# The feed-forward down projection of a decoder layer: three fp16 passes in place of fp32 matmuls

**Profiler page.** One profiled execution on the slowest core, in us unless ns is written; L12 is line 12 of the kernel. 1 busy time (PEld: TensorE's weight loads), 2 busy tenths in 40 slices (PEclk: granted clock), 3 DMA queues, 4 the chain that ended last, 5 costly groups with the idle time before them and its releaser, 6 DMA issues. The chain is left out here.

```text
span 1191.9 us, 28654 instructions
## 1 busy us (share of the span) xinstructions
PE 1064.8 (89%) x8018; PEld 594.3 (50%) x8018; DVE 935.3 (78%) x2146; ACT 640.5 (54%) x1405; POOL 663.8 (56%) x1223
## 2 busy tenths in 40 slices
PE   2988888874998999999999999999979999999984
PEld 1455444443444545544544544544435566566653
DVE  4888888973777877878878878878848889889882
ACT  1677777751666766766767767766741122212211
POOL 2777777746665676676666666666201342432342
PEclk9999999986999999999999999999989999999998
DMA  2111111211223121111121121111130011011101
GB/s 71 40 58 53 53 53 53 62 55 38 82 74 93 52 55 49 51 56 48 52 56 47 52 56 48 51 53 43 33 98 18 18 36 54 18 54 54 36 18 35
DMA packets 78916, 60.27 MB, mean 51 GB/s; under 512 B 14736, under 2 KB 77584, under 8 KB 78864
## 3 DMA queue, kind: packets, MB, share of 16 engines
q1 hardware_dynamic: 78864, 59.63, 17.2%
HBM read 34.15 MB, written 12.58 MB: 39 GB/s over the span
## 5 line engine op out<-in xcount | busy, mean ns | idle before, releaser
L1155 DVE TENSOR_REDUCE b_rowmax<-b_psS 128x2 f32<-128x512 f32 x512 | 340.4, 685 | 117.1 <-PE b_psS L915 115.0
L1087 ACT ACTIVATE b_prob<-b_psT 128x512 f32<-128x512 f32 x512 | 298.6, 598 | 93.2 <-PE b_psT L947 91.2
L1286 POOL TENSOR_SCALAR b_qbd<-b_dense,w_headmask 96x256 f16<-96x256 f16 x512 | 239.8, 487 | 107.6 <-DMA b_dense<-b_parts 107.6
L915 PE MATMUL b_psS<-b_dense,b_qbd 96*128 96x256 f16 x1024 | 200.3, 277 | 12.4 <-POOL b_qbd L1286 10.7
L947 PE MATMUL b_psT<-b_qbd,b_dense 97*128 97x512 f16 x512 | 195.4, 382 | 1.1 <-DMA b_qbd<-b_shiftT 1.1
L1641 POOL TENSOR_TENSOR c_h<-c_h,c_key 128x512 f32<-128x512 f32 x64 | 79.2, 1270 | 201.2 <-DVE c_key L1590 201.2
L961 PE MATMUL b_psO<-b_prob,b_vaug 128*32 128x256 f32 x2048 | 163.6, 391 | 0.2 <-ACT b_prob L1087 0.2
L1515 ACT ACTIVATE c_th<-c_psG 128x512 f32<-128x512 f32 x64 | 38.2, 597 | 206.4 <-PE c_psG L1458 206.4
L915 PEld LDWEIGHTS b_psS<-b_dense,b_qbd 96*128 96x128 f16 x1024 | 79.5, 98 | 106.2 <-issue 65.2
L1469 PE MATMUL c_psD<-w_wd,c_h 128*128 128x256 f32 x512 | 116.5, 387 | 9.0 <-POOL c_h L1641 9.0
L733 POOL TENSOR_SCALAR a_kbd<-a_qkT,a_headmask 128x256 f32<-128x256 f32 x256 | 116.9, 478 | 0.0
(11 more groups left out here) (144 smaller groups left out, 1808.8 us busy)
## 6 DMA issues: line engine op xcount, KB each, us to landing
b_dense<-b_parts SPq DMA_DIRECT2D x384, 32.0 KB, 1.9
a_xin<-in_x_dram SPq DMA_DIRECT2D x32, 128.0 KB, 2.1
a_xres<-in_x_dram SPq DMA_DIRECT2D x32, 128.0 KB, 2.0
x_dram<-w_a_xout SPq DMA_DIRECT2D x32, 128.0 KB, 1.9
w_b_xin<-x_dram SPq DMA_DIRECT2D x32, 128.0 KB, 2.1
w_b_cin<-in_ctx_dram SPq DMA_DIRECT2D x32, 128.0 KB, 2.1
b_xres<-x_dram SPq DMA_DIRECT2D x32, 128.0 KB, 2.0
x_dram<-w_b_xout SPq DMA_DIRECT2D x32, 128.0 KB, 1.9
```

Source lines behind the costliest of these rows:

```text
L915: mm = pe.matmul(psS[h % 2][:, tt, :], qbd[0:96, t.k, b, g, hh, tt * P:tt * P + P], dense[0:96, t.k, b, g, 1, :], start=True, stop=True)
L1087: act.activation(prob[:, c // 2, c % 2, :, :], psT[c % 2][:, :, :], ACT.Exp, scale=SCALE_B).then_inc(s_exp, 1)
L1155: nc.vector.tensor_reduce(rowmax[:, b, h // 4, h % 4, :], psS[h % 2][:, :, :], AX.X, ALU.max).then_inc(s_max, 1)
L1286: ins = nc.gpsimd.tensor_scalar(qbd[0:96, t.k, b, g, hh, :], dense[0:96, t.k, b, g, 0, :], W["headmask"][0:96, hh:hh + 1], 1.0, ALU.mult, ...
```

**Timings so far.**

| what | value |
|---|---|
| time, median of 3 | 1194.51 us |
| span of the profiled execution | 1191.9 us |
| busy: PE, DVE, ACT, POOL | 89%, 78%, 54%, 56% |
| feed-forward part in the profiled execution | from 877 us to the end |
| six gate and six up matmuls of one group (fp16, 512 columns), from start to start | 2.59 us (1048.68 to 1051.27) |
| idle before down matmuls, whole span: PE, PE weight loads | 9.0 us, 9.8 us |
| VectorE, one 128x2048 mask comparison | 2.29 us |
| GpSimd idle before the mask products, whole span | 201.2 us |

**Reference program.**

```python
def _sparsify_2to4(h):
    B, S, I = h.shape
    g = h.reshape(B, S, I // 4, 4)
    a = jnp.abs(g)
    _, idx = jax.lax.top_k(a, 2)
    pos = jnp.arange(4)
    mask = (pos == idx[..., 0:1]) | (pos == idx[..., 1:2])
    return (g * mask.astype(g.dtype)).reshape(B, S, I)
h = jax.nn.silu(jnp.einsum('bsh,hi->bsi', x, w_gate)) * jnp.einsum('bsh,hi->bsi', x, w_up)   # w_gate, w_up (256, 1024)
h_sparse = _sparsify_2to4(h)
return jnp.einsum('bsi,ih->bsh', h_sparse, w_down)                                         # w_down (1024, 256)
...
x = _layernorm(x + _L0_ffn_ref(x, L0_ffn_w_gate, L0_ffn_w_up, L0_ffn_w_down), axis=-1)
```

**Patch.** The masked values and the down weights are each split into a high fp16 part and the remainder in fp16, and each fp32 matmul becomes three fp16 matmuls (high by high, high by low, low by high). The weights are split once, at the start of the part, by ScalarE and VectorE. The masked values are split per group of 128x512: ScalarE rounds the high part (high_hidden), GpSimd subtracts it from the masked value (low_hidden). The hidden values are scaled by 2^-9 in the multiplication that makes them, and the scale is taken out again in the residual sum. The mask products signal per group, and one semaphore falls away.

```diff
--- before.py
+++ after.py
@@ -24,6 +24,7 @@
 SCALE_B = 8 ** -0.5
 EPS = 1e-5
 WSCALE = 64.0
+HSCALE = 2.0 ** -9
 ROUND = 12582912.0
 
 
@@ -1357,12 +1358,14 @@
 
         gparts = sb("gparts", [P, 2, 2, 4, 2, P], F16)
         uparts = sb("uparts", [P, 2, 2, 4, 2, P], F16)
+        dparts = sb("dparts", [P, 2, 2, 4, T], F16)
         xin = W["c_xin"]
         xres = sb("xres", [P, 2, NC, T], F32)
         xT = sb("xT", [P, 2, 2, 2, TOK], F16)
         th = sb("th", [P, 2, TOK], F32)
         sg = sb("sg", [P, 2, TOK], F32)
         h = sb("h", [P, 2, 2, 4, TOK], F32)
+        hparts = sb("hparts", [P, 2, 2, 4, TOK], F16)
         key = sb("key", [P, 4, TOK], F32)
         top = sb("top", [P, 2, TOK], F32)
         low = sb("low", [P, 2, TOK], F32)
@@ -1383,8 +1386,9 @@
         s_xt, s_xh, s_xT = sem("xt"), sem("xh"), sem("xT")
         s_wh, s_wl = sem("wh"), sem("wl")
         s_g, s_u, s_th, s_sg, s_h = sem("g"), sem("u"), sem("th"), sem("sg"), sem("h")
-        s_key, s_top, s_low = sem("key"), sem("top"), sem("low")
+        s_key, s_low = sem("key"), sem("low")
         s_t2, s_thr, s_mask, s_hm = sem("t2"), sem("thr"), sem("mask"), sem("hm")
+        s_hh, s_hl = sem("hh"), sem("hl")
         s_D, s_z, s_bn, s_mv = sem("D"), sem("z"), sem("bn"), sem("mv")
         s_ve, s_rs, s_mr, s_nm, s_y = sem("ve"), sem("rs"), sem("mr"), sem("nm"), sem("y")
         s_out = pair("out")
@@ -1460,15 +1464,18 @@
                     mm.then_inc(done, 1)
 
             def down(t, blk):
-                pe.wait_ge(s_hm, 2 * t.n + blk + 1)
+                pe.wait_ge(s_hl, 8 * t.n + 4 * blk + 4)
                 if blk == 0 and t.since(1):
                     pe.wait_ge(s_z, 4 * t.n)
+                if not t.since(1):
+                    pe.wait_ge(s_wl, 10)
                 for c in range(NC):
                     for j in range(4):
-
-                        mm = pe.matmul(psD[c // 2][:, c % 2, :], h[:, t.k, blk, j, c * P:c * P + P], wd[:, blk, j, :],
-                                       start=(blk == 0 and j == 0 and c % 2 == 0), stop=(blk == 1 and j == 3),
-                                       skip_group_check=True)
+                        for hp, wp in ((0, 0), (0, 1), (1, 0)):
+                            mm = pe.matmul(psD[c // 2][:, c % 2, :], hparts[:, hp, blk, j, c * P:c * P + P],
+                                           dparts[:, wp, blk, j, :],
+                                           start=(blk == 0 and j == 0 and c % 2 == 0 and hp == wp),
+                                           stop=(blk == 1 and j == 3 and hp == 1), skip_group_check=True)
                 mm.then_inc(s_D, 1)
 
             def body(it):
@@ -1497,6 +1504,17 @@
 
             high_weights(0)
 
+            def high_down():
+                for b in range(2):
+                    act.activation(dparts[:, 0, b, :, :], wd[:, b, :, :], ACT.Copy, scale=WSCALE).then_inc(s_wh, 1)
+
+            def high_hidden(t, blk, j):
+                n = 8 * t.n + 4 * blk + j
+                act.wait_ge(s_hm, n + 1)
+                if j == 0 and t.since(1):
+                    act.wait_ge(s_D, 2 * (t.n - 1) + blk + 1)
+                act.activation(hparts[:, 0, blk, j, :], h[:, t.k, blk, j, :], ACT.Copy).then_inc(s_hh, 1)
+
             def copy_turned(t):
                 for a in range(2):
                     act.wait_ge(s_xt, 2 * t.n + a + 1)
@@ -1514,6 +1532,11 @@
                                 act.wait_ge(s_sg, n - 1)
                             act.activation(th[:, j % 2, :], psG[j % 2][:, :], ACT.Tanh,
                                            scale=0.5 / WSCALE).then_inc(s_th, 1)
+                            if it.at(-1).there():
+                                high_hidden(it.at(-1), blk, j)
+                    elif it.at(-1).there():
+                        for j in range(4):
+                            high_hidden(it.at(-1), blk, j)
                     if blk == 1 and it.at(-2).there():
                         t = it.at(-2)
                         act.wait_ge(s_nm, t.n + 1)
@@ -1528,6 +1551,7 @@
                 if it.hi < 0:
                     for j in range(1, 4):
                         high_weights(j)
+                    high_down()
 
             run(act, body)
 
@@ -1558,8 +1582,9 @@
                 dve.wait_ge(s_sg, n + 1)
                 dve.wait_ge(s_u, n + 1)
                 if j == 0 and t.since(2):
-                    dve.wait_ge(s_D, 2 * (t.n - 2) + blk + 1)
-                nc.vector.tensor_tensor(h[:, t.k, blk, j, :], sg[:, j % 2, :], psU[j % 2][:, :], ALU.mult).then_inc(s_h, 1)
+                    dve.wait_ge(s_hl, 8 * (t.n - 2) + 4 * blk + 4)
+                nc.vector.scalar_tensor_tensor(out=h[:, t.k, blk, j, :], in0=sg[:, j % 2, :], scalar=HSCALE,
+                                               in1=psU[j % 2][:, :], op0=ALU.mult, op1=ALU.mult).then_inc(s_h, 1)
 
             def select_a(t, blk):
 
@@ -1569,13 +1594,13 @@
                 dve.wait_ge(s_h, 4 * u + 4)
                 if t.since(1) or blk > 0:
 
-                    dve.wait_ge(s_hm, u)
+                    dve.wait_ge(s_hm, 4 * u)
                 for j in range(4):
                     ins = nc.vector.tensor_scalar(key[:, j, :].bitcast(I32), h[:, t.k, blk, j, :].bitcast(I32), 0x7FFFFFFC, 3 - j,
                                                   ALU.bitwise_and, ALU.bitwise_or)
                 ins.then_inc(s_key, 1)
                 dve.wait_ge(s_key, u + 1)
-                nc.vector.tensor_tensor(top[:, :, :], key[:, 0:4:2, :], key[:, 1:4:2, :], ALU.max).then_inc(s_top, 1)
+                nc.vector.tensor_tensor(top[:, :, :], key[:, 0:4:2, :], key[:, 1:4:2, :], ALU.max)
                 nc.vector.tensor_tensor(low[:, :, :], key[:, 0:4:2, :], key[:, 1:4:2, :], ALU.min).then_inc(s_low, 1)
 
             def select_b(t, blk):
@@ -1597,7 +1622,7 @@
                     dve.wait_ge(s_D, 2 * t.n + 2)
                     if t.since(2):
                         dve.wait_ge(s_y, 4 * (t.n - 1))
-                    nc.vector.scalar_tensor_tensor(out=z[:, t.k, c, :], in0=psD[c // 2][:, c % 2, :], scalar=0.5 / WSCALE ** 2,
+                    nc.vector.scalar_tensor_tensor(out=z[:, t.k, c, :], in0=psD[c // 2][:, c % 2, :], scalar=0.5 / (WSCALE ** 3 * HSCALE),
                                                    in1=xres[:, t.k, c, :], op0=ALU.mult, op1=ALU.add).then_inc(s_z, 1)
                 for c in range(NC):
                     dve.wait_ge(s_z, 4 * t.n + c + 1)
@@ -1629,6 +1654,11 @@
                 if it.hi < 0:
                     for j in range(1, 4):
                         low_weights(j)
+                    for b in range(2):
+                        dve.wait_ge(s_wh, b + 9)
+                        nc.vector.scalar_tensor_tensor(out=dparts[:, 1, b, :, :], in0=wd[:, b, :, :], scalar=WSCALE,
+                                                       in1=dparts[:, 0, b, :, :], op0=ALU.mult,
+                                                       op1=ALU.subtract).then_inc(s_wl, 1)
 
             run(dve, body)
 
@@ -1638,8 +1668,16 @@
                 u = 2 * t.n + blk
                 pool.wait_ge(s_mask, u + 1)
                 for j in range(4):
-                    ins = nc.gpsimd.tensor_tensor(h[:, t.k, blk, j, :], h[:, t.k, blk, j, :], key[:, j, :], ALU.mult)
-                ins.then_inc(s_hm, 1)
+                    nc.gpsimd.tensor_tensor(h[:, t.k, blk, j, :], h[:, t.k, blk, j, :], key[:, j, :], ALU.mult).then_inc(s_hm, 1)
+
+            def low_hidden(t, blk):
+                for j in range(4):
+                    n = 8 * t.n + 4 * blk + j
+                    pool.wait_ge(s_hh, n + 1)
+                    if j == 0 and t.since(1):
+                        pool.wait_ge(s_D, 2 * (t.n - 1) + blk + 1)
+                    nc.gpsimd.tensor_tensor(hparts[:, 1, blk, j, :], h[:, t.k, blk, j, :], hparts[:, 0, blk, j, :],
+                                            ALU.subtract).then_inc(s_hl, 1)
 
             def scale(t):
                 pool.wait_ge(s_mv, t.n + 1)
@@ -1660,7 +1698,9 @@
 
             def body(it):
                 if it.at(-1).there():
+                    low_hidden(it.at(-1), 0)
                     masked(it.at(-1), 1)
+                    low_hidden(it.at(-1), 1)
                 if it.at(-2).there():
                     scale(it.at(-2))
                 if it.there():
```

**Predicted.** TensorE was taken to set the pace before, with the new round closing through GpSimd's subtractions: 1194.5 + 16 (seven rounds) + 5.0 (tail subtractions) - 1.8 (last down projection) = 1214, plus one for the clock: 1215 us, range 1205 to 1225.

**Outcome.** Change in run time: +3.7%.

The kernel after takes 1238.86 us (median of 4 runs, 1235.46 to 1239.52) beside 1194.39 us (median of 4 runs, 1191.53 to 1194.96) for the kernel before. The ratio is 1.0373, with a 95% interval of 1.0356 to 1.039. The profiled execution has a span of 1237.9 us (1191.9 before).

A forecast was written before the change was run, and what follows sets the result against it.

The forecast's parts named there:

- TensorE's gain: Down projection, feed-forward: 48 fp16 matmuls at 107 ns, 5.2 us per half instead of 6.9; 3.4 us less per tile.
- The chain mask product, high part, subtraction, norm factors, output scaling, copy, next round: Feed-forward round: work queued behind GpSimd's subtractions closes it at about 37.7 us, 2.3 more, for seven rounds: +16 us.
- The prediction's way to a faster kernel: GpSimd subtracts with an fp16 operand in half the time: round near 34.7 us, about 1191 us; faster by over 0.2%: 0.08.
- VectorE's and GpSimd's other operations at the durations of the kernel before: Feed-forward round: norm factors about 2.2 us on GpSimd; no term for slower VectorE operations.
- VectorE in TensorE's place: Feed-forward stage: the prediction had TensorE set the pace, 35.4 us per tile of 512 tokens, hardly resting.
- The tail: End of the kernel: last four subtractions unhidden, +5.0 us; last down projection, 8.85 us, about 1.8 shorter.
- The clock: TensorE: idle stretches may lower its clock, as in the tail; one microsecond added.

**Why the prediction was wrong.**

The direction was right: slower was forecast with a chance of 0.88, and it is slower. The size was not: 1215 us (1205 to 1225) against 1238.86 us.

The main cause of the outcome is the four subtractions on GpSimd that each half of a tile needs for its low parts. With all of the change but these (low parts zero, every matmul, every high part and its wait kept) the kernel took 1173.0 us, 21.6 less than the kernel before. With pairs of memsets of 1.25 us in place of each subtraction, and with key operations that read one operand from PSUM, no group of VectorE's operations was stretched and it took 1215.5: so the new pass in GpSimd's queue and the waits for it cost about 42.5 us, the dearer keys of that run (2.47 us for four, 1.43 undisturbed) included. With the real subtractions and keys it takes 1238.9, another 23.4. At least 17 of these, and by the clock's small share below nearly all, are contention: GpSimd's and VectorE's operations hold each other up. A round is the time from one tile of 512 tokens to the next, and the keys are the four VectorE operations that prepare the choice of two values out of four for half a tile.

- **TensorE's gain: right.** Half a tile's down projection was priced at 5.2 us in place of 6.9. At the full 2.4 GHz the 48 matmuls show 5.41 us where the 32 fp32 instructions showed 7.07, the same 1.7 less.
- **The chain mask product, high part, subtraction, norm factors, output scaling, copy, next round: right as a mechanism.** It was priced at 37.7 us a round. With the contention taken out and the waits left in, the round was 37.2 us and the time 1215.5 us. A subtraction was priced at 1.27 us, like a mask product, and is 1.27 on average. The prediction's way to a faster kernel was a subtraction with an fp16 operand in half that time; undisturbed, in the tail, four take 4.48 us beside 4.93 for four mask products, a tenth less and not half.
- **VectorE's and GpSimd's other operations at the durations of the kernel before: this is the step that failed.** The prediction had no term for what the subtractions do to an engine that waits for none of them. VectorE's key operation goes from 420 to 1190 ns. It can't start before the mask products release the key buffer, and the subtractions follow these at once, so the two meet in every half but the first. Four keys take 4.2 to 5.2 us in place of 1.43. Then, in six of the rounds, the maximum of the keys meets the last subtraction: on 128x1024 it takes 2.06 us in place of 1.23. Two norm factor operations on 4 columns meet the maximum and the minimum and take 1.05 and 1.89 us where they take 0.19 and 1.03 alone. The norm factors were priced at 2.2 us and take 3.7. The round is 40.6 us, where 37.7 was forecast.
- **Contention without the change.** In the kernel before, with its fp32 matmuls and with the same number of subtractions into a spare tile, for which no matmul waits, the keys took 1340 ns and the kernel 1233.6 us (one run), 39.1 us more. With memsets of equal length and keys that read one operand from PSUM it took 1205.4 us (one run). Of the 39.1 us, about 28 (1233.6 - 1205.4) thus hang on what the operations are and what they read, and the rest on GpSimd's queue, the dearer keys and a start 2.3 us later. No run changed only the keys or only what GpSimd reads, so which property of the two operations makes them contend is not shown by the runs.
- **VectorE in TensorE's place.** The prediction had TensorE set the pace and no limit from VectorE. In the kernel after, VectorE is busy for 184.5 of the 200 us from 950 to 1150, and TensorE for 172.2 (173.0 and 200.0 before). With the copy of the next tile's tokens moved ahead of the output scaling, so that the round no longer waits for the norm factors, the kernel took 1230.2 us and a round 39.1, with VectorE busy for 192.1 of the 200 us: that is VectorE's work with slow keys, and no chain through the output scaling. The kernel after, with that chain in it, takes 8.6 us more.
- **The tail, priced at +5.0 us for four subtractions that nothing hides and -1.8 for a shorter last projection: right in kind, but a term is missing.** The last subtractions add 4.4 us and the last projection, at 7.96 us in place of 8.85, gives back 0.9, half of what was forecast. The missing term is again the keys: 5.16 us in place of 1.43 for the last half, 3.7 us. The two steps before it, from mask products to mask products, with four keys slowed in the same way in each, are 1.0 and 2.7 us longer. From the mask products at 1154.43 to the end the kernel loses 11.0 us.
- **The clock.** The prediction added one microsecond for it. The granted clock from 950 to 1150 us was 1.00 in the kernel before and is 0.94 after; behind idle stretches of TensorE of 2 to 4 us the first half's 48 matmuls take 7.02 to 7.08 us (granted clock 0.76 over the stretch from 1083.20, a mix of 1.2 and 2.4 GHz) in six of seven rounds, and 5.42 in the seventh. In the kernel after this is nearly hidden by the slower VectorE: the four subtractions of the second half took 5.05 us in one piece in the round with the full clock, and 5.38 with a wait of 0.43 us for ScalarE in one with the lower clock.

The Trainium skill states the mechanism in its page "SBUF — State Buffer", section "Who interferes with whom": VectorE has one pair of SBUF ports of its own and shares the other with GpSimd; a `tensor_scalar` can enter a mode that uses both pairs, and then whichever side issues first has the shared one for a whole instruction; a VectorE operation with two SBUF inputs contends with a GpSimd operation that reads SBUF, but not with one that only writes. This case's trace agrees: the 32-bit key operations between SBUF tiles went from 420 to 1190 ns beside subtractions; the maximum, with two SBUF inputs, took 2.06 us beside a subtraction and 1.22 to 1.23 beside memsets; and the multiplications that read one operand from PSUM took 687 ns before and after, also beside the mask products. That the two sides take turns instruction by instruction is this case's reading, from four keys that last as long as four subtractions.

**What to carry to other kernels.**

Before work is moved to GpSimd, list what VectorE does in the same stretch and what those operations read: here a 32-bit operation with a scalar from SBUF to SBUF (1190 ns in place of 420) and one with two SBUF inputs (2.06 us in place of 1.23) could not be priced at their undisturbed durations beside a GpSimd operation that reads SBUF. Look at buffer releases too: an operation that waits for GpSimd to let go of a tile starts when GpSimd begins its next work, and here it met it in every half but the first. And where a change makes one engine faster, here TensorE by 22 us, ask which new pass on another engine pays for it, and on which path the results of that pass lie.

**What the runs showed of the hardware that was not expected.**

The contention is lopsided: four key operations of 1.43 us together last 4.83 us beside four subtractions, and the four subtractions 5.04 us, where the last four, undisturbed, take 4.48. A GpSimd operation on 4 columns is stretched from 0.19 to 1.05 us by a VectorE maximum, so size doesn't protect it. In the trace such a wait counts as busy time of the instruction that waits, not as idle time: VectorE looks busier by 55 us, 53 of them in the keys and the maximum (71.2 us in place of 22.8, and 24.6 in place of 19.6), and the chain of waits doesn't name the contention. And a GpSimd memset of 128x512 fp16 takes 0.53 us, and of 128x736 0.71.
